# Softmax attention: projection in one PSUM bank, output products in their own, and a new order of VectorE's work

**Trace summary.** How to read it: one execution, slowest core, us unless ns; L and a number is a source line. 1 busy time by engine, 2 the same in 40 slices (tenths; PEclk the granted TensorE clock), 3 DMA queues, 4 the chain that set the end, 5 groups by cost and what they waited for, 6 DMA issues and landing times.

```text
span 1158.9 us, 22477 instructions
## 1 busy us (share of the span) xinstructions
PE 926.3 (80%) x6232; PEld 686.3 (59%) x6233; DVE 547.0 (47%) x1767; ACT 413.2 (36%) x1490; POOL 384.9 (33%) x505
## 2 busy tenths in 40 slices
PE   0059999997698888888887888889853999999994
PEld 0048878886466666666665666667641665555552
DVE  4467745554245555644555455554543332332331
ACT  2122111211245544434444344443611444444441
POOL 3137842423212122413224132241332333333333
PEclk9999979998568888878778787886865999999997
DMA  3422261000101111121112111111116323232220
GB/s 99 126 75 57 58 210 65 0 0 10 35 23 46 49 49 50 45 62 52 53 45 56 47 48 35 27 43 42 26 36 207 54 43 45 39 43 45 43 37 4
DMA packets 69328, 61.71 MB, mean 53 GB/s; under 512 B 19524, under 2 KB 64817, under 8 KB 68741
## 3 DMA queue, kind: packets, MB, share of 16 engines
q1 hardware_dynamic: 53317, 48.22, 14.3%
q0 software_dynamic: 14784, 11.86, 6.3%
q10 hardware_dynamic: 1152, 0.80, 0.2%
HBM read 32.13 MB, written 17.26 MB: 43 GB/s over the span
## 4 chain that ended last, share of the span: by engine, by line
PE 44%; DMA 20%; DVE 14%; issue 12%; SPq 4%; POOL 3%; DVEq 1%; ACT 1%; POOLq 1%; ACTq 0%
DMA out<-ys,stream_rows 17%; PE misc L1569 8%; PE sc L1538 5%; PE proj L1493 4%; PE sc L1392 4%; PE proj L1499 3%; DVE shift L1159 3%; PE o_bank L1438 3%; PE o_bank L1561 3%; PE spare_bank L1549 3%; PE sc L1415 2%; SPq L385 2%; PE proj L1427 2%; DVE pr L1170 1%; PE misc L1415 1%
## 5 line engine op out<-in xcount | busy, mean ns | idle before, releaser
L1159 DVE TENSOR_REDUCE shift<-sc 88x2 f32<-88x176 f32 (+1 forms) x192 | 73.7, 423 | 220.6 <-PE sc L1538 214.9
L674 POOL DMA_INDIRECT out<-ys,stream_rows x60 | 92.8, 1547 | 178.9 <-DVE ys L1350 118.9
L783 ACT COPY pT<-spare_bank 88x352 f32<-88x352 f32 x144 | 64.7, 449 | 231.5 <-PE spare_bank L1549 230.9
L771 ACT ACTIVATE pr<-sc,shift 88x88 f32<-88x88 f32 (+1 forms) x384 | 137.1, 366 | 20.9 <-DVE shift L1159 20.8
L594 POOL TENSOR_TENSOR rot<-turn_c,turn_s 96x176 f32<-96x176 f32 (+1 forms) x64 | 37.2, 581 | 225.1 <-DVE turn_s L1151 198.6
L1569 PE MATMUL misc<-wout,oT 128*88 128x192 f32 x384 | 96.1, 417 | 0.9 <-DVEq L1177 0.6
L1493 PE MATMUL proj<-xrT,w 128*128 128x176 f32 (+1 forms) x256 | 64.7, 384 | 31.8 <-DVE turn_s L1151 31.2
L1569 PEld LDWEIGHTS misc<-wout,oT 128*88 128x88 f32 x384 | 76.5, 208 | 21.5 <-issue 11.8
L1549 PE MATMUL spare_bank<-ident,pr 88*88 88x88 f32 x576 | 82.0, 273 | 6.9 <-ACT pT L783 5.3
L1350 DVE TENSOR_SCALAR ys<-sc,wv_ 128x192 f32<-128x192 f32 x60 | 25.1, 418 | 125.5 <-DMA out<-ys,stream_rows 124.9
L1538 PE MATMUL sc<-kT,qT 64*88 64x88 f32 (+1 forms) x768 | 79.4, 337 | 3.3 <-DMA qT<-rot 3.3
(11 more groups left out here) (216 smaller groups left out, 1986.9 us busy)
## 6 DMA issues: line engine op xcount, KB each, us to landing
qT<-rot SPq DMA_DIRECT2D x384, 22.0 KB, 1.8
stream_rows<-rows_d SPq DMA_DIRECT2D x60, 98.0 KB, 1.9
wgu<-in_wgu SPq DMA_DIRECT2D x10, 576.0 KB, 4.1
wdn<-in_wdn SPq DMA_DIRECT2D x2, 2304.0 KB, 11.5
kT<-rot SPq DMA_DIRECT2D x192, 22.0 KB
wgu<-in_wgu SPq DMA_DIRECT2D x2, 1728.0 KB, 9.5
X<-in_x SPq DMA_DIRECT2D x4, 750.0 KB
all_scores<-scores_d SPq DMA_DIRECT2D x4, 488.3 KB
```

What stands on the lines that cost most here:

```text
L674: pool.indirect_dma_start(out=out.rearrange("b t d -> (b t) d"), out_offset=bass.IndirectOffsetOnAxis(ap=xg[:, slot, D:D + 1].bitcast(I32) ...
L771: ins = act.activation(pr[:, s % 2, e, m * w:(m + 1) * w], sc3[0:T, (2 * s + e) % 3, m * w:(m + 1) * w], ACT.Exp, bias=shift[:, s % 2, e, ...
L783: act.copy(pT[:, PBUF[q], :], PT2[0:T, 0:2 * S]).then_inc(s_pT, 1)
L1159: dve.tensor_reduce(shift[:, s % 2, e], src, AX, ALU.max, negate=True).then_inc(s_shift, 1)
```

**Old kernel.**

| | us |
|---|---|
| median of 3 runs | 1161.98 (1155.05 to 1163.97) |
| profiled execution | 1161.22, span 1158.9 |
| TensorE (matmul) busy | 926.3 (80%) |
| VectorE busy | 547.0 (47%) |
| ScalarE busy | 413.2 (36%) |
| GpSimd busy | 384.9 (33%) |

**Task.**

```python
x_kept = top_k_tokens(x, 0.7)                 # 16 x 250 x 192 -> 16 x 175 x 192
h = x_kept
h = h + linear_attention(layernorm(h))        # 8 heads, decay, not touched by the change
g = layernorm(h)
# the stage the change acts on: 12 query heads, 3 key/value heads of 64
q, k, v = split(rms_norm(g, norm1_w) @ w_qkv)
q, k = rope(q), rope(k)
attn = softmax(causal(q @ k.T / 8))
g2 = g + (attn @ v) @ w_out
m = rms_norm(g2, norm2_w)
logits = m @ w_router                         # 16 experts, top 2
h = h + g2 + experts(m, top2(logits))         # w_gate_up, silu, w_down
```

**Modification.** The projection contracts 192 as 96 plus 96 and keeps its two results side by side in one bank `proj`; the bank set free, `outp`, takes the output products. VectorE rotates first in a slot, then takes the maxima; the router's parts move to other slots. The scaling of the rows (`rms_rows`) moves from VectorE to GpSimd. TensorE does the router's product in slot 2 and the counts in slot 3, and some waits for `misc` go. ScalarE copies logits in slot 2 and the rows to send in slot 3. The larger weight buffer leaves room for one expert's weights less before the expert stage.

```diff
-W3 = NKV * QW + KW + VW
+W3 = 2 * (NKV * QW + KW) + VW
-NEARLY = 10
+NEARLY = 9
-        proj = ctx.enter_context(nc.psum_tensor("proj", [128, 2, 512], F32))
+        proj = ctx.enter_context(nc.psum_tensor("proj", [128, 512], F32))
+        outp = ctx.enter_context(nc.psum_tensor("outp", [128, 512], F32))
...
-        OUT2, LOGIT, CUM = misc[0:T, 0:D], misc[0:T, 0:2 * E], misc[0:T, 0:GR * E]
+        OUT2, LOGIT, CUM = outp[0:T, 0:D], misc[0:T, 0:2 * E], misc[0:T, 0:GR * E]
# GpSimd
+            def rms_rows(b):
+                pool.wait_ge(s_x3, b + 1)
+                wait(pool, s_xTp2, b)
+                for h in range(2):
+                    n = bass.ds(2 * b + h, 1)
+                    ins = pool.tensor_tensor(xr[:, h:h + 1, :], M[:, n, 0:D], rr2[:, n].unsqueeze(2).broadcast_to([T, 1, D]), ALU.mult)
+                ins.then_inc(s_xr, 1)
...
                 if nxt is not None:
                     rotate(nxt, 3)
+                if nxt2 is not None:
+                    rms_rows(nxt2)
                 if prev is not None:
                     norm3(prev)
# ScalarE
-                    if s == 1 and weights is not None:
+                    if s == 0 and weights is not None:
                         weight_exp(weights)
...
                     if s == 2 and prev2 is not None:
+                        logit_copy(prev2, u, group)
+                    if s == 3 and prev2 is not None:
                         put(prev2, u, gu, turn)
-                    if s == 3 and prev2 is not None:
-                        logit_copy(prev2, u, group)
# VectorE
                 for s in range(NPU):
+                    if 1 <= s <= NGR and nxt is not None:
+                        rope(nxt, s - 1)
                     peak(b, s)
                     if s:
                         share(b, s - 1)
...
-                    if group is not None and u == 0 and s in (0, 3):
-                        router(group, gu, 2 if s == 0 else 4)
-                    if 1 <= s <= NGR and nxt is not None:
-                        rope(nxt, s - 1)
                     if s == 2 and prev is not None:
                         close2(prev, 0)
-                    if s == 3 and nxt2 is not None:
-                        rms_rows(nxt2)
                     if s == 5 and prev is not None:
                         close2(prev, 1)
-                    if group is not None and u == 0 and s in (1, 4):
-                        router(group, gu, 3 if s == 1 else 5)
-                    if group is not None and u == 1 and s >= 4:
-                        router(group, gu, s - 4)
+                    if group is not None and u == 0 and s in (0, 4, 5):
+                        router(group, gu, {0: 3, 4: 4, 5: 5}[s])
+                    if group is not None and u == 1 and s >= 3:
+                        router(group, gu, s - 3)
# TensorE
             def project2(b, u, n):
...
-                for c in range(2):
-                    pe.matmul(proj[0:w, c, 0:S], w3[:, c, lo:lo + w], xrT[:, u, c, :], start=True, stop=False, skip_group_check=True)
-
-            def project2_halves(b, u, n):
...
-                pe.matmul(proj[0:w, 0, 0:S], w3[KH:128, 2, lo:lo + w], xrT[KH:128, u, 1, :], start=False, stop=True,
-                          skip_group_check=True)
-                pe.matmul(proj[0:w, 1, 0:S], w3[0:KH, 2, lo:lo + w], xrT[0:KH, u, 0, :], start=False, stop=True,
-                          skip_group_check=True).then_inc(s_proj, 1)
+                for half in range(2):
+                    for c in range(2):
+                        ins = pe.matmul(proj[0:w, half * S:(half + 1) * S], w3[:, c, half * (NKV * QW + KW) + lo:half * (NKV * QW + KW) + lo + w],
+                                        xrT[:, u, c, :], start=c == 0, stop=c == 1)
+                ins.then_inc(s_proj, 1)
...
             def transpose_m(b):
                 pe.wait_ge(SM["m"], b + 1)
-                pe.wait_ge(s_h2, 2 * b + 2)
-                wait(pe, SM["mT"], b)
+                wait(pe, SM["logit_in"], b)
+                if isinstance(b, int):
+                    wait(pe, SM["cum_read"], b // 2 - 1)
+                else:
+                    pe.wait_ge(SM["cum_read"], GROUP[0] - 2)
...
                     if s == 1 and prev is not None:
-                        if prev2 is not None:
-                            pe.wait_ge(SM["mT"], prev2 + 1)
                         output2(prev, 0)
-                    if s == 2 and group is not None:
-                        pe.wait_ge(s_h2, 2 * prev + 1)
+                    if s == 2 and prev2 is not None:
+                        route(prev2)
+                    if s == 3 and group is not None:
+                        pe.wait_ge(SM["logit_in"], prev2 + 1)
                         count(group)
-                    if s == 3 and prev2 is not None:
-                        if group is not None:
-                            pe.wait_ge(SM["cum_read"], group + 1)
-                        else:
-                            pe.wait_ge(s_h2, 2 * prev + 1)
-                        route(prev2)
                     if s == 4 and prev is not None:
-                        if prev2 is not None:
-                            pe.wait_ge(SM["logit_in"], prev2 + 1)
                         output2(prev, 1)
```

More of the change, by code:

```diff
@@ L207, in build @@
         wdn = right(ctx, "wdn", [FF // 3, E * 3 * D])
-        w3 = right(attn, "w3", [128, 3, W3])
+        w3 = right(attn, "w3", [C, 2, W3])
         norm2w = right(attn, "norm2w", [T, D])
@@ L211, in build @@
         turn = right(attn, "turn", [128, 2, 3, S])
-        norm1c = right(attn, "norm1c", [128, 3])
+        norm1c = right(attn, "norm1c", [C, 2])
         causal_b = right(attn, "causal_b", [T, T], BF16)
@@ L215, in build @@
         xr = right(attn, "xr", [T, 2, D])
-        xrT = right(attn, "xrT", [128, 2, 2, S])
+        xrT = right(attn, "xrT", [C, 2, 2, S])
         brief = ExitStack()
@@ L353, in build @@
         Q1A, Q1B, SC1A, SC1B, TX1 = bank
-        R1 = [proj[:, 0, :], proj[:, 1, :]]
+        R1 = [proj, outp]
         O1 = o_bank
@@ L372, in build @@
         PT2 = spare_bank
-        OUT2, LOGIT, CUM = misc[0:T, 0:D], misc[0:T, 0:2 * E], misc[0:T, 0:GR * E]
+        OUT2, LOGIT, CUM = outp[0:T, 0:D], misc[0:T, 0:2 * E], misc[0:T, 0:GR * E]
         TOTAL = misc[:, GR * E:(GR + 1) * E]
-        GATE = [bank[3], proj[:, 0, :]]
-        UP = [spare_bank, proj[:, 1, :]]
+        GATE = [bank[3], proj]
+        UP = [spare_bank, outp]
         @block.sync
@@ L493, in _ @@
                 n = (E - NEARLY) // 2 * EW3
-                sp.dma_start(wgu[:, lo + q * n:lo + (q + 1) * n], a["wgu"][:, lo + q * n:lo + (q + 1) * n]).then_inc(SM["we"], 16)
+                hi = E * EW3 if q else lo + n
+                sp.dma_start(wgu[:, lo + q * n:hi], a["wgu"][:, lo + q * n:hi]).then_inc(SM["we"], 16)
             with sp.Fori(1, NMT // NX) as i:
@@ L615, in dispatch, with batch @@
                                             in_offset=None).then_inc(s_rows[u], 16)
-            def batch(b, prev, nxt, group=None, gu=0, half=0):
+            def batch(b, prev, nxt, nxt2, group=None, gu=0, half=0):
                 if nxt is not None:
@@ L642, in pair @@
             def pair(i, group=None, gu=0, first=False, last=False):
-                batch(2 * i, None if first else 2 * i - 1, 2 * i + 1, group, gu, 0)
-                batch(2 * i + 1, 2 * i, None if last else 2 * i + 2, group, gu, 1)
+                batch(2 * i, None if first else 2 * i - 1, 2 * i + 1, None if last else 2 * i + 2, group, gu, 0)
+                batch(2 * i + 1, 2 * i, None if last else 2 * i + 2, None if last else 2 * i + 3, group, gu, 1)
+            rms_rows(0)
             for n in range(NGR):
@@ L648, in _ @@
             norm2(B - 1, 1)
+            rms_rows(1)
             pair(0, first=True)
@@ L752, in xrT_copy @@
                 act.wait_ge(s_xTp2, b + 1)
-                act.copy(xrT[:, u], proj[:, :, 0:S]).then_inc(s_xrT, 1)
+                act.copy(xrT[:, u], proj[0:C, 0:2 * S].rearrange("p (c t) -> p c t", c=2)).then_inc(s_xrT, 1)
             def val_copy(b, u):
                 act.wait_ge(s_vproj, b + 1)
-                act.copy(val[:, u], proj[0:T, :, 0:VW]).then_inc(s_val, 1)
+                act.copy(val[:, u], proj[0:T, 0:2 * VW].rearrange("p (h v) -> p h v", h=2)).then_inc(s_val, 1)
             def exponent(b, s, e):
@@ L1118, in _ @@
             ch.leave(B // 2 - 4)
[L1119 to L1126, removed]
             body(B - 2, 0, B - 3, B - 4, None)
@@ L1131, in _ @@
             dve.wait_ge(SM["c3"], 16 * 8)
-            rms_rows(0)
-            for c in range(3):
+            for c in range(2):
                 dve.tensor_scalar(w3[:, c, :], w3[:, c, :], norm1c[:, c:c + 1], None, ALU.mult)
@@ L1148, in rope @@
                 wait(dve, s_rot, NGR * b + n - 1)
-                src = proj[0:w, :, 0:S]
+                src = proj[0:w, 0:2 * S].rearrange("p (a t) -> p a t", a=2)
```

(52 more changed lines are left out.)

**Effect.** New time over old: 0.9551, so faster.

The changed kernel takes 1116.66 us (median of 4 runs, 1103.08 to 1122.13) against 1159.53 us before; the ratio is 0.9551, with a 95% interval of 0.9455 to 0.9647. The ratio is lower than that of the medians (1116.66 / 1159.53 = 0.963), because the medians are over all runs and the ratio leaves out disturbed ones; of the changed kernel it uses 1103.08 and 1111.88 us. The profiled execution of the changed kernel is the fastest of the four (1103.08 us, span 1101.3), so the two traces differ by 57.6 us, more than the medians.

A forecast was written before the change was run, and what follows sets the result against it. TensorE was taken to set the pace in the softmax attention, busy 418 of 500 us. Waits -46, projection +23, clock -20 and new waits +8 made -35 us, so 1128 us, range 1098 to 1156.

The forecast's parts named there:

- The rotation's wait: Softmax attention, TensorE waiting for the rotation that frees the projection bank: 16 of 20 us should go.
- The waits for the shared bank: Softmax attention, TensorE waiting for the bank of output product, counts and logits: 12.3 and 4.8 us should go.
- The wait for the normalised rows: Softmax attention, TensorE waiting for VectorE's normalised rows: 13 of 35 us should go, with shorter router parts ahead.
- The new waits: Some waits come back elsewhere because GpSimd has two more operations per batch: +8 us.
- The projection: TensorE in the attention: eight passes, about 1.3 us instead of 1.05 from start to start, +23 us at clock 0.81.
- The clock: TensorE in the attention: fewer waits raise the mean clock from 0.81 to 0.85, giving back 20 us of 418.
- The expert's weights that come later: One expert's weights more are loaded late; the forecast gave that nothing.
- The feared way to the slower side: Attention: early rotation stalls on GpSimd's last, delaying maxima, exponents and transposes; 1185 us; slower by over 1% 0.07.

**Why the prediction was right in its time, and which of its terms were off.**

**The main cause.** The kernel became faster because VectorE rotates at the start of a slot, so that TensorE no longer waits for the projection's bank, and most of that gain is TensorE's clock. That order alone, on the old kernel, gives 1107.32 us, ratio 0.9554, and the whole change gives 1116.66, ratio 0.9551; the change without that order gives 1185.24, ratio 1.0217. With the order alone the attention's same matmuls took 31.5 us less busy time (466.3 to 434.8) at a mean clock of 0.84 instead of 0.79, while only 16 us of idle time went. In the changed kernel, with its dearer projections, the bank of its own and the router's new slots are needed as well: without them it takes 1176.96 us, ratio 1.0117.

**The rotation's wait: right, but priced too low.** The prediction took 16 us for it, and 20 us for the clock over all waits. The wait did go, from 20.0 us between 350 and 850 us, or 29.9 in the whole attention, to nothing. Its worth, clock included, was 52 us alone on the old kernel (ratio 0.9554) and 77 us in the changed one (ratio 1.0217 against 0.9551; here and below, "by the ratios" means the difference of two ratios to the kernel before, times 1160 us).

**The waits for the shared bank: right, and priced too low too.** 12.3 and 4.8 us were to go and went. Put back into the changed kernel, together with the old router slots, they cost 66 us by the ratios (1176.96 us, ratio 1.0117). That about half of this is the clock's price was shown by filling them: with eight unread matmuls ahead of each wait for the counts and three ahead of each wait for the logits the same kernel took 1139.81 us, 37 us less (32 by the ratios), though no data came earlier. Time at half rate in the attention fell from 280 to 188 us.

**The wait for the normalised rows: too hopeful.** 13 us were forecast of it and 6 came (35.4 to 29.2). By the code those rows need the last output product, GpSimd's inverse root and VectorE's division of the slot before; one wait of 2.15 us in the changed kernel ends behind just this chain (inverse root until 479.2, divisions until 480.4, rows until 481.1 us). That the shorter router part took only a little out of it is an argument; no run shows it.

**The new waits: right.** +8 us were forecast for waits that come back, GpSimd having more to do, and TensorE waits 7.2 us in the attention for GpSimd's scaled rows. The wait of 6.5 us for them in the prologue was not foreseen.

**The projection: size right, effect wrong when alone.** +23 us were forecast at a clock of 0.81, which is 19 us at the full rate. A group now takes 1.28 us from start to start instead of 1.03, and the work at the full rate rose by 19 us with the projection alone changed and by 18 in the full change. But alone on the old kernel it made 1213.75 us, ratio 1.0486, which is some 56 us. In its attention, 43 us longer, 31 us more were lost to the half rate, though TensorE waited no longer than before (89.1 us idle against 96.1).

**The clock: the term that was furthest off.** "With fewer waits I take the mean clock from 0.81 to 0.85, which gives back 20 us of 418" took the direction right and the size too small. In the whole attention the clock went from 0.79 to 0.85, and the busy time lost to the half rate, counted in windows of half a microsecond, from 105 to 69 us: 35 us, beside 52 us of idle time that went. It is also the larger part of why the parts don't add up (the order takes 34 us of half-rate loss and 16 of idle time off the old kernel, and 52 and 27 off the changed one): by the ratios the order alone gives -52 us, the rest without the order +25, and both together again -52.

**Why the total was near all the same.** Forecast were -46 for waits, +8 for new ones, +23 for the passes and -20 for the clock, together -35 us (1161.98 less 35 is 1127; the prediction says 1128). 1116.66 lies in the range of 1098 to 1156. Between the two traces it was -52 us of idle time in the attention (forecast: -38), -35 at the half rate (-20), +18 of work at the full rate, and +11 outside the attention, 8 of them in the prologue, together -58. So two terms were too small by some 14 and 15 us, and the 11 us outside the attention, which no term foresaw, hid part of it: that the total was not further off is partly luck. The idle time is larger than forecast because the rotation's waits at the start of the attention went too. The expert's weights that come later, put at nothing, cost under a microsecond. The feared way to the slower side, maxima held up by a rotation that waits for GpSimd, didn't come: of VectorE's 144.0 us of idle time ahead of the rotations, TensorE's projection ends 140.4.

**What is open.** Each batch of the changed kernel still has a half-rate spell, mostly of 6 to 10 us, behind the wait of about 2 us for the normalised rows; filling that one, or the waits for the rotation on the old kernel, wasn't tried. That the rotation's waits cost through the clock is read from the busy time of unchanged matmuls, not from filling them. Bank and router slots were only moved together. Why the dearer projections lower the clock without longer waits is not known: with the order in place on the old kernel, adding them and GpSimd's scaled rows took it from 1107.32 to 1176.96 us, while TensorE's idle time in the attention fell from 80 to 61 us.

**What to carry to other kernels.**

Where TensorE sets the pace and its granted clock is under 1, price a wait by its own length plus the time at half rate that follows it, and look at the busy time of unchanged matmuls to see it; the length alone gives no price, as the kernel shows that waited less and was 70 us slower (1176.96 us against 1107.32). Put the operation that frees the bank TensorE needs next at the head of the other engine's slot, ahead of work that itself waits. Before paying for a larger change that needs such an order, try the order alone: here the rest, with dearer projections, added nothing to it.

**What the runs showed of the hardware.**

- A wait of 1.76 us, in a window of 2 us in which TensorE was busy 0.64 us, was followed by about 13 us at the half clock, although TensorE was busy 11.4 of the 12 us from 514 to 526; while at half rate, a group of eight passes took 2.69 us instead of 1.44. The Trainium skill, "TensorE: Matmul & The Clock Gate", in "Part 1: The HAM clock gate (the "warmup" mystery)", says that the throttled state is the default and activity releases it. The same part says that this gate knows the full and the half rate only; the traces agree with the two rates, with windows at 1.00 and 0.50 and only the changing ones between.
- Matmuls whose result nobody reads made the kernel 37 us faster (1176.96 to 1139.81 us; 32 by the ratios) when they filled such waits.
- With VectorE rotating first in both kernels, dearer projections and the scaled rows on GpSimd took the time at half rate in the attention from 167 to 280 us, although TensorE's idle time there fell from 80 to 61 us.
- Two 64-row passes in different banks ran side by side in the kernel before (0.41 and 0.31 us for two pairs). The Trainium skill, "TensorEngine Tiling (Array Packing)", in "Gotcha 1: PSUM Pressure", says that different row tiles cannot use one bank at the same time. No run here tried that; the change, which has both results in one bank, doesn't pair.
- VectorE's division of the probabilities slowed from 543 to 656 ns in the mean while its median stayed (520 and 521) and the longest was 1.86 us; with the scaled rows back on VectorE it was 610 ns. Most of this comes with the new order: with the order alone on the old kernel the mean was 612 ns, with the whole change but the order 556. It has two operands in SBUF, and some of the long ones lie beside GpSimd's work; that this slows them is not shown. In the timeline of the changed kernel (start, duration, work):

```profile
475.18 1.93 DVE L1175 TENSOR_TENSOR pr<-pr,rden 88x352 f32<-88x352 f32 x2
...
475.33 0.96 POOL L605 TENSOR_TENSOR xr<-stream_rows,rr 88x192 f32<-88x192 f32 x2
```
